# Rope high parts from ScalarE to GpSimd, and a new order of the small jobs, in a latent-attention kernel

## The chip, the cores and the metric

The kernel runs on one core of a Trainium2 chip. The metric is the time of one execution in microseconds (us), measured on the device. PE is TensorE, ACT is ScalarE, DVE is VectorE, POOL is GpSimd, and SP is SyncE, which here only issues transfers.

## The reference

Causal attention with a latent key/value of width 64 and rope, multiplied by a gate from a feed-forward network, on 2048 rows of width 256, 16 heads, all in float32:

```
xn = layernorm(x)
q = (xn @ wq) per head: q_nope (128), q_pe (64)
ckv, k_pe = split(xn @ wkv_a);  ckv = rmsnorm(ckv) * kv_norm_scale
k_nope, v = split(ckv @ wkv_b) per head
q_pe, k_pe = rope(q_pe), rope(k_pe)
s = softmax(causal((q_nope, q_pe) . (k_nope, k_pe) * 192 ** -0.5)) . v @ wo
g = silu(ffn(xn)),  ffn = down(silu(gate) * up)
out = x + s * g
```

## The kernel before

**Units.** The keys are kept in latent form (64 latent rows and 64 rope rows make one operand of 128), so the query weights are multiplied with the key weights first. The heads go in 8 pairs, A and B. A pair has 16 units (`PU`), numbered k = 0 to 15; an even unit is head A's, an odd one head B's. A unit takes two query tiles of 128 rows, one from the end and one from the start of the sequence, so that every unit has 2176 columns of scores, in three parts m = 0, 1, 2. Float32 accuracy is made of a high and a low half of each operand, three products each.

**One unit, by engine.** PE makes the scores (L623) of the next unit as soon as ACT's exponentials have freed their PSUM banks, then the products with the values (L639 to L641) of the unit two before, then the small jobs of the unit. DVE takes the row maxima (L945, L943, L948), then its part of the jobs, then the low part of one of the parts 1 and 2 (L954). ACT makes the exponentials (L806), the fp16 high parts of the probabilities (L729, out of `hl`), and between them its part of the jobs of the unit before. POOL makes the low part of part 0 and of the smaller of the parts 1 and 2 (L1113, out of `hl`) and then the steps that `POOL_OWN` and `POOL_NEXT` list for that unit. SP issues two transposing transfers per unit from `hl` to `pT` (L460 after POOL's first low part, L468 after the others). ACT may write `hl` of a unit only when the transpose of the unit two before has landed. Each engine runs its instructions in the order written.

**Small jobs.** `JOBS_BEFORE`, `JOBS_OWN` and `JOBS_NEXT` are tables written by hand: at which unit PE does which job, for the pair before (its last outputs), this pair, or the next one. ACT and DVE do their part one unit later. A query job `qA3` ... `qB1` projects one group of 512 query rows of a head (six matrix products); ACT copies 64 rope rows into `q_pe` and 64 latent rows into `Q_hi`. The groups come in the order 3, 0, 2, 1. `wqT`, `wkvT`, `wabs`, `wvo` prepare weights, `outT` transposes four normalised output tiles and `outP` multiplies them into the accumulator, two tiles to a half a or b.

**Rope.** For each group, when both heads' rows are in `q_pe` (A in partitions 0 to 63, B in 64 to 127), POOL multiplies by the cosine (step 0, into `pe`), SP swaps the halves with four transfers into `q_swap` (L454), POOL multiplies these by the sine (step 1) and adds (step 2). Then `rope_high` on ACT (L785 to L796) makes three copies: head A's rounded high part into `Q_hi`, head B's rows moved to partitions 0 to 63 in `pe_b`, head B's high part. POOL then subtracts to get the low parts (`A3lo`, `B3lo`, ...). `q_pe`, `q_swap` and `pe` have two buffers, `pe_b` one. In the setup of the first pair, DVE makes head A's low parts of two groups (`split_first`). POOL also splits the rope columns of the next pair's query weights at unit 6 (`wpe_hi`, `wpe_lo`); PE's query jobs wait for them.

**Last pair.** It prepares the feed-forward weights in place of a next pair: SP loads them after unit 6 (`load_ffn`), POOL scales them at units 8 and 9, PE transposes them (`FFN_COUNT` jobs per unit). The feed-forward network follows the loop; the last output jobs run inside it (`OUT_LAST`).

Of the kernel before, what the change touches and what calls it, by code (L numbers as in the profile page):

```python
# [127 lines left out]
JOBS_BEFORE = {0: ["outP2b"], 2: ["outT3"], 3: ["outP3a", "outP3b"]}  # L128
JOBS_OWN = {0: ["qB2"], 1: ["qA1"], 2: ["qB1"], 5: ["wvo"], 6: ["outT0"], 7: ["outP0a"], 8: ["outP0b"], 10: ["outT1"],
            11: ["outP1a", "outP1b"], 14: ["outT2"], 15: ["outP2a"]}  # L130
JOBS_NEXT = {4: ["wqT", "wkvT"], 5: ["wabs"], 7: ["qA3"], 8: ["qB3"], 9: ["qA0"], 10: ["qB0"], 15: ["qA2"]}
JOBS_FIRST = {0: ["qA2"]}
FFN_COUNT = {8: 1, 9: 2, 10: 1, 12: 2, 13: 2, 14: 1, 15: 2}

EARLY = {PU * PAIRS - 1: (0, 2), PU * PAIRS: (2, 4)}
# [93 lines left out]
def mla_gated_ffn_kernel(nc, x, wq, wkv_a, wkv_b, wo, kv_scale, gate_w, up_w, down_w, gate_s, up_s,  # L229
                         down_s, cos_in, sin_in, cosT_in, sinT_in, out):  # L230
    with ExitStack() as ctx:
# [1051 lines left out]
```

## Time and profile before

| | |
|---|---|
| median of 3 runs | 1092.98 us (1091.6 to 1100.86) |
| profiled execution | 1093.28 us, of which its span is 1091.5 us |
| busy, share of the span | PE 971.0 us (89%), DVE 739.6 (68%), ACT 790.7 (72%), POOL 716.4 (66%) |
| chain of work that ended last | PE 36%, POOL 17%, ACT 13%, issue 11%, DVE 8%, DMA 8%, SP's queue 6% |
| mean granted clock of PE | 0.953 of full speed |

The span runs from the first to the last instruction. A row of the page or of a query gives a line of the kernel, the engine, what is written from what, how often, the busy time and the mean of one; behind a bar or in brackets stands the time that the engine idled before it and what ended that. "SPq" is SP's queue. PE's ends are modelled, and a busy PE is not PE at its peak. The spans of POOL are rough.

### The profile page before, as it was taken

What the parts mean: (1) busy time and instruction counts of PE and PEld (TensorE: products, weight loads), DVE (VectorE), ACT (ScalarE), POOL (GpSimd) and SP (SyncE); (2) the same over time, 40 slices, a digit from 0 to 9 for tenths busy, and PEclk for the clock granted to TensorE, in tenths of its full rate; (3) what the DMA queues carried; (4) which work ended last, traced back from release to release, by engine and by line L of the source; (5) the groups of instructions that cost most, each with busy time, mean ns of one, the idle gap of its engine ahead of it and who ended that gap; (6) DMA issues with size and microseconds to landing.
All of it is one profiled execution on the core that took longest, in us unless ns stands there. A gap on an engine that the chain in (4) does not pass through costs nothing.

```text
span 1091.5 us, 26364 instructions
## 1 busy us (share of the span) xinstructions
PE 971.0 (89%) x10560; PEld 839.1 (77%) x10560; DVE 739.6 (68%) x1093; ACT 790.7 (72%) x1157; POOL 716.4 (66%) x514
## 2 busy tenths in 40 slices
PE   5648988999898979998989899979899997889998
PEld 5636877878787868786878787868787786777887
DVE  5747767777777767686778777877767785762134
ACT  1439887888788877888788878887888786663222
POOL 3657867696759685878487848784878576723231
PEclk7879998999999999998999999999989998899999
DMA  5019999999999989999999999998999999992001
GB/s 169 10 49 171 184 171 178 176 181 181 185 170 176 196 165 171 171 178 178 170 182 176 181 180 183 186 179 167 177 175 179 158 177 196 187 168 78 1 20 59
DMA packets 591978, 170.23 MB, mean 156 GB/s; under 512 B 574064, under 2 KB 585968, under 8 KB 591856
## 3 DMA queue, kind: packets, MB, share of 16 engines
q1 hardware_dynamic: 587376, 167.89, 86.3%
q8 instruction: 84, 1.38, 0.5%
q10 hardware_dynamic: 4480, 0.66, 0.4%
q14 instruction: 38, 0.31, 0.1%
HBM read 15.41 MB, written 2.10 MB: 16 GB/s over the span
## 4 chain that ended last, share of the span: by engine, by line
PE 36%; POOL 17%; ACT 13%; issue 11%; DVE 8%; DMA 8%; SPq 6%; ACTq 1%; POOLq 0%; DVEq 0%
PE s_ps L623 14%; PE s_ps L525 9%; POOL hl L1113 8%; ACT hl L729 6%; PE slot_ps L525 5%; POOL pe L1113 4%; ACT prob L806 4%; DMA pT<-hl 4%; SPq L468 3%; DVE part_max L945 3%; POOL q_swap L1113 3%; DVE hl L954 2%; PE o_ps L525 2%; PE o_ps L640 2%; ACT QB_hi L729 2%
## 5 line engine op out<-in xcount | busy, mean ns | idle before, releaser
L1113 POOL TENSOR_TENSOR hl<-prob,hl 128x1024 f16<-128x1024 f32 (+4 forms) x256 | 407.4, 1592 | 218.7 <-ACT hl L729 208.3
L806 ACT ACTIVATE prob<-s_ps,neg_max 128x1024 f32<-128x1024 f32 (+7 forms) x384 | 318.3, 863 | 113.7 <-DVE neg_max L948 80.3
L945 DVE TENSOR_REDUCE part_max<-s_ps 128x1 f32<-128x1024 f32 (+7 forms) x256 | 245.0, 986 | 152.5 <-PE s_ps L623 140.3
L729 ACT ACTIVATE hl<-prob 128x1024 f16<-128x1024 f32 (+7 forms) x384 | 296.4, 806 | 29.8 <-DMA pT<-hl 27.8
L639 PE MATMUL o_ps<-v,pT 128*128 128x65 f16 x2176 | 230.9, 194 | 5.3 <-DMA pT<-hl 3.9
L640 PE MATMUL o_ps<-v,pT 128*128 128x64 f16 x2176 | 231.3, 196 | 0.0
L641 PE MATMUL o_ps<-v,pT 128*128 128x65 f16 x2176 | 230.0, 193 | 0.0
L954 DVE TENSOR_TENSOR hl<-prob,hl 128x1024 f16<-128x1024 f32 (+3 forms) x128 | 170.6, 1333 | 73.8 <-ACT hl L729 72.4
L639 PEld LDWEIGHTS o_ps<-v,pT 128*128 128x128 f16 x2176 | 205.9, 97 | 6.4 <-DMA pT<-hl 4.6
L641 PEld LDWEIGHTS o_ps<-v,pT 128*128 128x128 f16 x2176 | 205.2, 100 | 0.0
L640 PEld LDWEIGHTS o_ps<-v,pT 128*128 128x128 f16 x2176 | 204.5, 98 | 0.0
L623 PE MATMUL s_ps<-K_hi,QB_hi 128*128 128x512 f32 (+3 forms) x320 | 131.4, 411 | 50.7 <-ACT prob L806 50.6
L623 PE MATMUL s_ps<-K_hi,QA_hi 128*128 128x512 f32 (+3 forms) x320 | 125.3, 392 | 20.2 <-ACT prob L806 10.9
L623 PE MATMUL s_ps<-K_lo,QB_hi 128*128 128x512 f32 (+3 forms) x320 | 123.7, 387 | 0.0
L623 PE MATMUL s_ps<-K_hi,QB_lo 128*128 128x512 f32 (+3 forms) x320 | 123.7, 386 | 0.0
L623 PE MATMUL s_ps<-K_hi,QA_lo 128*128 128x512 f32 (+3 forms) x320 | 118.0, 369 | 0.0
L623 PE MATMUL s_ps<-K_lo,QA_hi 128*128 128x512 f32 (+3 forms) x320 | 117.6, 367 | 0.0
L623 PEld LDWEIGHTS s_ps<-K_hi,QB_hi 128*128 128x128 f32 x320 | 65.0, 203 | 66.9 <-ACT prob L806 56.5
L943 DVE TENSOR_REDUCE neg_max<-s_ps 128x1 f32<-128x256 f32 (+7 forms) x128 | 96.3, 752 | 4.3 <-PE s_ps L626 2.4
L623 PEld LDWEIGHTS s_ps<-K_hi,QA_hi 128*128 128x128 f32 x320 | 61.0, 191 | 32.7 <-ACT prob L806 14.1
L1247 POOL TENSOR_TENSOR hid_lo<-hid,hid_hi 128x512 fp32r<-128x512 f32 x24 | 31.5, 1311 | 72.5 <-ACT hid_hi L729 72.5
L623 PEld LDWEIGHTS s_ps<-K_hi,QB_lo 128*128 128x128 f32 x320 | 65.4, 204 | 10.9
(182 smaller groups left out, 1919.0 us busy)
## 6 DMA issues: line engine op xcount, KB each, us to landing
q_swap<-q_pe SPq DMA_DIRECT2D x128, 64.0 KB, 2.1
pT<-hl SPq DMA_TRANSPOSE x256, 5.1
wq_sb<-in_L_attn_wq_dram SPq DMA_DIRECT2D x8, 384.0 KB, 4.2
acc<-in_L_attn_x_dram SPq DMA_DIRECT2D x4, 512.0 KB, 6.6
wo_sb<-in_L_attn_wo_dram SPq DMA_DIRECT2D x8, 256.0 KB, 4.0
x_in<-in_L_attn_x_dram SPq DMA_DIRECT2D x1, 2048.0 KB, 9.6
out_dram<-y SPq DMA_DIRECT2D x8, 256.0 KB, 2.1
wkvs<-in_L_attn_wkv_b_dram SPq DMA_DIRECT2D x8, 128.0 KB, 4.2
```

The lines of the kernel that those rows point to most:

```text
L468: sp.dma_start_transpose(pT12[:, u % 2], hl12[:, u % 2, :]).then_inc(turned12[u % 2], 16)
L525: last = nc.tensor.matmul(out_ap, a, b, start=(i == 0), stop=(i == n - 1))
L623: mm = nc.tensor.matmul(s_ps[:, b, 0:c], a[:, q], kk[:, k0 + c0:k0 + c0 + c], start=(j == 0), stop=(j == 2 and not ends))
L639: nc.tensor.matmul(whole, pT[:, b, :], v[:, kb, 0:LORA + 1], start=(m != 1 and b == 0), stop=False)
L640: nc.tensor.matmul(part, pT[:, b, :], v[:, kb, LORA + 1:VW], start=False, stop=False)
L641: last = nc.tensor.matmul(whole, pT[:, n + b, :], v[:, kb, 0:LORA + 1], start=False, stop=(m > 0 and b == n - 1))
L729: return nc.scalar.activation(dst, src, ACT.Copy)
L806: nc.scalar.activation(prob_of(u, m), score_bank(u, m), ACT.Exp, bias=neg_max[:, r:r + 1]).then_inc(exp_done, 1)
L943: nc.vector.tensor_reduce(neg_max[:, r:r + 1], src, AX.X, ALU.max, negate=True).then_inc(max_ready, 1)
L945: nc.vector.tensor_reduce(part_max[:, u % 2, m:m + 1], src, AX.X, ALU.max).then_inc(part_done, 1)
L954: nc.vector.tensor_tensor(both[:, w:2 * w], prob_of(u, m), both[:, 0:w], ALU.subtract).then_inc(lo_dve, 1)
L1113: return lambda: nc.gpsimd.tensor_tensor(dst, a, b, op)
```

## The change

High parts of the rope rows are made on POOL, as a multiplication by one, for both heads (new steps `A3hi`, `B3hi`, ...; in the setup DVE makes head A's two). ACT's `rope_high` becomes `rope_of_b`, which only moves head B's rows into `pe_b`, one unit later than before (units 4, 6, 12, 14). `pe_b` gets a second buffer; `q_pe` and `q_swap` lose theirs, so that a query copy and a swap wait for the group just before instead of the one before that. The low parts of POOL move by up to two units. The jobs are laid out anew: outT and outP of this pair one to four units later, wvo from unit 5 to 7, wkvT and wabs a unit later; outT2 of the last pair runs behind the loop. The load of wo goes from behind unit 7 to behind unit 8, that of the feed-forward weights from behind unit 6 to behind unit 4, and their scaling on POOL comes earlier too.

```diff
-JOBS_BEFORE = {0: ["outP2b"], 2: ["outT3"], 3: ["outP3a", "outP3b"]}
-JOBS_OWN = {0: ["qB2"], 1: ["qA1"], 2: ["qB1"], 5: ["wvo"], 6: ["outT0"], 7: ["outP0a"], 8: ["outP0b"], 10: ["outT1"],
-            11: ["outP1a", "outP1b"], 14: ["outT2"], 15: ["outP2a"]}
-JOBS_NEXT = {4: ["wqT", "wkvT"], 5: ["wabs"], 7: ["qA3"], 8: ["qB3"], 9: ["qA0"], 10: ["qB0"], 15: ["qA2"]}
+JOBS_BEFORE = {3: ["outP2a", "outP2b"], 4: ["outT3"], 5: ["outP3a"], 6: ["outP3b"]}
+JOBS_OWN = {0: ["qB2"], 1: ["qA1"], 2: ["qB1"], 7: ["wvo"], 8: ["outT0"], 11: ["outP0a", "outP0b"], 12: ["outT1"],
+            13: ["outP1a", "outP1b"], 14: ["outT2"]}
+JOBS_NEXT = {4: ["wqT"], 5: ["wkvT"], 6: ["wabs"], 7: ["qA3"], 8: ["qB3"], 9: ["qA0"], 10: ["qB0"], 15: ["qA2"]}
...
-FFN_COUNT = {8: 1, 9: 2, 10: 1, 12: 2, 13: 2, 14: 1, 15: 2}
+FFN_COUNT = {7: 1, 8: 1, 9: 2, 10: 2, 12: 1, 14: 2, 15: 2}
...
-OUT_LAST = {0: ("outP2a", PAIRS - 1), 1: ("outP2b", PAIRS - 1), 5: ("outT3", PAIRS - 1), 7: ("outP3a", PAIRS - 1), 8: ("outP3b", PAIRS - 1)}
+OUT_LAST = {j: (name, PAIRS - 1) for j, name in ((0, "outT2"), (1, "outP2a"), (2, "outP2b"), (5, "outT3"), (7, "outP3a"), (8, "outP3b"))}
...
+def side(h, g):
+    return [f"{h}{g}hi", f"{h}{g}lo"]
...
-    (r, 0) for r in ["B3lo"] + rope(0) + ["B0lo"]]
-POOL_NEXT = {1: ["wkvs"], 6: ["wpe_hi", "wpe_lo"], 9: rope(3)[:1], 10: rope(3)[1:], 11: ["A3lo", "B3lo"] + rope(0)[:1], 12: rope(0)[1:],
-             13: ["A0lo", "B0lo"]}
-POOL_OWN = {1: rope(2)[:1], 2: rope(2)[1:], 3: ["A2lo", "B2lo"] + rope(1)[:1], 4: rope(1)[1:], 5: ["A1lo", "B1lo"]}
-POOL_FFN = {6: ["up_zero", "up_scale_zero", "down_zero"], 8: ["up_scaled0", "up_scaled1"], 9: ["down_scaled"]}
-
-ROPE_HI_OWN, ROPE_HI_NEXT = {3: 2, 5: 1}, {11: 3, 13: 0}
+    (r, 0) for r in side("B", 3) + rope(0) + side("B", 0)]
+POOL_NEXT = {1: ["wkvs"], 6: ["wpe_hi", "wpe_lo"], 9: rope(3)[:1], 10: rope(3)[1:], 11: rope(0)[:1] + side("A", 3), 12: rope(0)[1:] + ["B3hi"],
+             13: ["B3lo"] + side("A", 0), 14: side("B", 0)}
+POOL_OWN = {1: rope(2)[:1], 2: rope(2)[1:], 3: rope(1)[:1] + side("A", 2), 4: rope(1)[1:] + ["B2hi"], 5: ["B2lo"] + side("A", 1), 6: side("B", 1)}
+POOL_FFN = {4: ["up_zero", "up_scale_zero", "down_zero"], 6: ["up_scaled0"], 7: ["up_scaled1"], 8: ["down_scaled"]}
+
+ROPE_B_OWN, ROPE_B_NEXT = {4: 2, 6: 1}, {12: 3, 14: 0}
...
-        q_pe = ab("q_pe", [P, 2, BANK])
-        q_swap = ab("q_swap", [P, 2, BANK])
+        q_pe = ab("q_pe", [P, BANK])
+        q_swap = ab("q_swap", [P, BANK])
         pe = ab("pe", [P, 2, BANK])
-        pe_b = ab("pe_b", [LORA, BANK])
+        pe_b = ab("pe_b", [LORA, 2, BANK])
...
-                if n >= 2:
-                    before = GROUP_ORDER[(n - 2) % NG], (n - 2) // NG
+                if n >= 1:
+                    before = GROUP_ORDER[(n - 1) % NG], (n - 1) // NG
                     sp.wait_ge(pool_done, POOL.after((f"rope{before[0]}.2", before[1])))
...
-                if pair < PAIRS - 1 and k == 7:
+                if pair < PAIRS - 1 and k == 8:
                     sp.wait_ge(slot_ready, after("ready", ("wvo", pair)))
                     load_wo(pair + 1)
-                if pair == PAIRS - 1 and k == 6:
+                if pair == PAIRS - 1 and k == 4:
                     load_ffn()
...
-                    if n >= 2:
-                        before = GROUP_ORDER[(n - 2) % NG], (n - 2) // NG
-                        act.wait_ge(swapped, 64 * (n - 1))
+                    if n >= 1:
+                        before = GROUP_ORDER[(n - 1) % NG], (n - 1) // NG
+                        act.wait_ge(swapped, 64 * n)
                         act.wait_ge(pool_done, POOL.after((f"rope{before[0]}.0", before[1])))
...
-            def rope_high(g, pair):
+            def rope_of_b(g, pair):
 
                 n = group_no(g, pair)
                 act.wait_ge(pool_done, POOL.after((f"rope{g}.2", pair)))
-                if n >= 1:
-                    before = GROUP_ORDER[(n - 1) % NG], (n - 1) // NG
+                if n >= 2:
+                    before = GROUP_ORDER[(n - 2) % NG], (n - 2) // NG
                     act.wait_ge(pool_done, POOL.after((f"B{before[0]}lo", before[1])))
-                if pair > 0:
-                    act.wait_ge(scores_ready, queries_free(1, g, pair))
-                copy(queries(Q_hi, 0, g)[0:ROPE, :], pe[0:ROPE, n % 2, :])
-                copy(pe_b[:], pe[ROPE:P, n % 2, :])
-                copy(queries(Q_hi, 1, g)[0:ROPE, :], pe[ROPE:P, n % 2, :]).then_inc(rope_hi, 1)
+                copy(pe_b[:, n % 2, :], pe[ROPE:P, n % 2, :]).then_inc(rope_b, 1)
...
-                dve.wait_ge(rope_hi, group_no(g, 0) + 1)
+                dve.wait_ge(pool_done, POOL.after((f"rope{g}.2", 0)))
+                then_wait(nc.vector.tensor_copy(hi, src))
                 nc.vector.tensor_tensor(lo, src, f32(hi), ALU.subtract).then_inc(queries_split, 1)
...
-                run((name, pair), tt(lo, src, hi.bitcast(F32), ALU.subtract), (rope_hi, n + 1))
+                if name.endswith("hi"):
+                    free = ((scores_ready, queries_free(head, g, pair)),) if pair > 0 else ()
+                    added = ((rope_b, n + 1),) if head else ()
+                    run((name, pair), tt(hi, src, ones[0:ROPE, :].to_broadcast([ROPE, BANK]), ALU.mult), *free, *added)
+                else:
+                    run((name, pair), tt(lo, src, hi.bitcast(F32), ALU.subtract))
```

## Rows read from the trace of the kernel before

**Rows 1.** Busy time by stretch: units 2-8, 9-10, 11-15, 0-1.

```profile
core 0: us, PE busy (x) PEld busy (x) DVE busy (x) ACT busy (x) POOL busy (x), PEclk, DMA share, GB/s
538.96:586.10 47.14, 43.61 (x533) 37.92 (x530) 36.81 (x54) 41.29 (x63) 39.47 (x27) 1.00 1.07 179
586.10:599.47 13.37, 13.37 (x158) 11.72 (x156) 10.58 (x17) 11.64 (x16) 7.36 (x5) 1.00 0.99 187
599.47:634.77 35.30, 29.78 (x385) 25.22 (x384) 26.14 (x35) 28.32 (x40) 29.65 (x20) 1.00 1.10 183
634.77:649.14 14.37, 14.07 (x159) 12.08 (x156) 10.33 (x16) 11.42 (x16) 5.69 (x5) 1.00 0.93 172
sum 110.18, PE 100.83 PEld 86.94 DVE 83.86 ACT 92.66 POOL 82.17; mean PE 25.21 PEld 21.73 DVE 20.97 ACT 23.16 POOL 20.54
```

**Rows 2.** Waits: us in total, times, longest us.

```profile
ACT QA_hi L729 <- POOL pe L1113: 28.4, 17, 5.2
ACT hl L729 <- DMA pT<-hl: 27.8, 18, 5.3
```

**Rows 3.** Instruction groups by shape, ACT: busy us, mean ns, idle before.

```profile
L729 ACT ACTIVATE QA_hi<-pe 64x512 fp32r<-64x512 f32 x32 | 20.2, 631 | 28.8 <-POOL pe L1113 28.4
```

**Rows 4.** The same view, POOL.

```profile
L1113 POOL TENSOR_TENSOR hl<-prob,hl 128x1024 f16<-128x1024 f32 x128 | 274.9, 2148 | 141.9 <-ACT hl L729 135.6
L1113 POOL TENSOR_TENSOR QA_lo<-pe,QA_hi 64x512 fp32r<-64x512 f32 x30 | 49.3, 1643 | 2.3
...
L1113 POOL TENSOR_TENSOR wkvs<-wkvs,scale_sb 64x512 f32<-64x512 f32 x8 | 8.3, 1035 | 16.6 <-ACT hl L729 10.4 <-issue 5.8 <-POOL pe L1113 0.3
```

**Rows 5.** Timeline of POOL, units 2 to 6: start us, duration us, idle before.

```profile
544.46 3.62 POOL L1113 TENSOR_TENSOR hl<-prob,hl 128x1024 f16<-128x1024 f32 x2
...
569.16 1.21 POOL L1113 TENSOR_TENSOR hl<-prob,hl 128x384 f16<-128x384 f32 x1 [1.03 <-ACT hl L729]
570.44 1.29 POOL L1113 TENSOR_TENSOR QA_lo<-pe,QA_hi 64x512 fp32r<-64x512 f32 x1
...
577.79 0.73 POOL L1113 TENSOR_TENSOR wc_lo<-wq_sb,wc_hi 128x256 fp32r<-128x256 f32 x1
```

**Rows 6.** Timeline of PE, unit 7: outP0a, then qA3, then the next scores.

```profile
580.33 0.36 PE L525 MATMUL slot_ps<-wvo_hi,oT_hi 128*128 128x256 f32 x1
...
581.12 0.40 PE L525 MATMUL slot_ps<-xT_hi,wc_hi 128*128 128x512 f32 x1
...
582.50 0.39 PE L623 MATMUL s_ps<-K_hi,QB_hi 128*128 128x512 f32 x1
```

**Rows 7.** Timeline of SP's queue, units 8 to 14.

```profile
587.74 3.00 SPq L460 DMA_TRANSPOSE pT<-hl  x1
...
593.43 2.88 SPq L454 DMA_DIRECT2D q_swap<-q_pe  x4
...
628.34 3.15 SPq L460 DMA_TRANSPOSE pT<-hl  x1
```

**Rows 8.** DMA issues: count, KB each, median us from issue to landing.

```profile
q_swap<-q_pe SPq DMA_DIRECT2D x128, 64.0 KB, 2.1
```

**Rows 9.** Timeline of ACT, unit 10: the copy of qA0's rope rows.

```profile
596.98 0.58 ACT L729 ACTIVATE q_pe<-slot_ps 64x512 f32<-64x512 f32 x1
```

**Rows 10.** Timeline of ACT, last pair: first exponentials of units 11 and 15.

```profile
943.39 1.60 ACT L806 ACTIVATE prob<-s_ps,neg_max 128x1024 f32<-128x1024 f32 x2
...
965.87 1.38 ACT L806 ACTIVATE prob<-s_ps,neg_max 128x1024 f32<-128x1024 f32 x2
```

**Rows 11.** Tile QA_lo: duration ns min/median/max, first and last start us.

```profile
L1113 POOL TENSOR_TENSOR QA_lo<-pe,QA_hi x30: 1275/1297/2225, 105.2 to 904.8; 64x512 fp32r<-64x512 f32 x30
```

**Rows 12.** Timeline of SP's queue, last pair: first and last load of load_ffn.

```profile
915.89 0.58 SPq L430 DMA_DIRECT2D up_raw<-in_L_ffn_gate_w_dram  x1
...
921.84 0.47 SPq L438 DMA_DIRECT2D down_scale<-in_L_ffn_down_s_dram  x1
```

**Rows 13.** Timeline of POOL in the setup.

```profile
65.47 1.26 POOL L1113 TENSOR_TENSOR q_swap<-q_swap,sinT 128x512 f32<-128x512 f32 x1 [1.33 <-DMA q_swap<-q_pe]
```

More of the change, by code:

```diff
@@ L358, in mla_gated_ffn_kernel @@
         queries_split = sem("queries_split")
-        swapped, rope_hi = sem("swapped"), sem("rope_hi")
+        swapped, rope_b = sem("swapped"), sem("rope_b")
         scores_ready, part_done, max_ready = sem("scores_ready"), sem("part_done"), sem("max_ready")
@@ L453, in swap @@
                     a, b = slice(i * half, (i + 1) * half), slice((i ^ 1) * half, (i ^ 1) * half + half)
-                    sp.dma_start(q_swap[a, n % 2, :], q_pe[b, n % 2, :]).then_inc(swapped, 16)
+                    sp.dma_start(q_swap[a, :], q_pe[b, :]).then_inc(swapped, 16)
             def turn_first(u):
@@ L748, in prep_job @@
                     n = group_no(g, pair)
-                    if n >= 2:
-                        before = GROUP_ORDER[(n - 2) % NG], (n - 2) // NG
-                        act.wait_ge(swapped, 64 * (n - 1))
+                    if n >= 1:
+                        before = GROUP_ORDER[(n - 1) % NG], (n - 1) // NG
+                        act.wait_ge(swapped, 64 * n)
                         act.wait_ge(pool_done, POOL.after((f"rope{before[0]}.0", before[1])))
-                    copy(q_pe[h * ROPE:(h + 1) * ROPE, n % 2, :], ps[0:ROPE, :])
+                    copy(q_pe[h * ROPE:(h + 1) * ROPE, :], ps[0:ROPE, :])
                     if pair > 0:
@@ L830, in _ @@
                 if name == ("qA0", 0):
-                    rope_high(3, 0)
-            rope_high(0, 0)
+                    rope_of_b(3, 0)
+            rope_of_b(0, 0)
             for u in range(NU + 1):
@@ L842, in _ @@
                     pair, k = divmod(u, PU)
-                    if k in ROPE_HI_OWN:
-                        rope_high(ROPE_HI_OWN[k], pair)
-                    if k in ROPE_HI_NEXT and pair < PAIRS - 1:
-                        rope_high(ROPE_HI_NEXT[k], pair + 1)
+                    if k in ROPE_B_OWN:
+                        rope_of_b(ROPE_B_OWN[k], pair)
+                    if k in ROPE_B_NEXT and pair < PAIRS - 1:
+                        rope_of_b(ROPE_B_NEXT[k], pair + 1)
                     prob_high(u, 1)
@@ L1135, in rope_step @@
                     done = ((queries_split, n - 1),) if 2 <= n < 4 else ()
-                    run((name, pair), tt(turned, q_pe[:, n % 2, :], cosT[:, query_cols(g)], ALU.mult), (hi_done, after("hi", (f"qB{g}", pair))),
+                    run((name, pair), tt(turned, q_pe[:], cosT[:, query_cols(g)], ALU.mult), (hi_done, after("hi", (f"qB{g}", pair))),
                         (tables_loaded[g], 32), *done)
                 elif i == 1:
-                    run((name, pair), tt(q_swap[:, n % 2, :], q_swap[:, n % 2, :], sinT[:, query_cols(g)], ALU.mult), (swapped, 64 * (n + 1)))
+                    run((name, pair), tt(q_swap[:], q_swap[:], sinT[:, query_cols(g)], ALU.mult), (swapped, 64 * (n + 1)))
                 else:
-                    run((name, pair), tt(turned, turned, q_swap[:, n % 2, :], ALU.add))
+                    run((name, pair), tt(turned, turned, q_swap[:], ALU.add))
             def split_step(name, pair):
@@ L1231, in _ @@
             rotate_key(3)
-            split_step("B3lo", 0)
+            for name in side("B", 3):
+                split_step(name, 0)
             for name in rope(0):
                 rope_step(name, 0)
-            split_step("B0lo", 0)
+            for name in side("B", 0):
+                split_step(name, 0)
             for u in range(NU):
```

4 lines of the change are left out of this document (2 added, 2 removed).

## Prediction, written before the changed kernel ran

> **What bounds the kernel now.** I read the busy time by stretch first, then the waits, then the timelines of POOL, PE and SP where these pointed.
>
> The main loop runs 8 pairs of heads of 16 units each. The pair that I cut into stretches, from unit 2 to the next pair's unit 2, takes 110.18 us [rows 1]; each stretch begins with a unit's first exponential. In it no engine is full: PE is busy 100.83, ACT 92.66, DVE 83.86, POOL 82.17 (PE's ends are modelled, so it is less full than it looks). The bound changes from stretch to stretch, and the reader should see in the four rows where POOL and ACT stand close to the length and where they don't. In units 2 to 8 POOL is busy 39.47 of 47.14; in units 9 and 10 PE is busy throughout; in units 11 to 15 POOL is busy 29.65 and ACT 28.32 of 35.30; in units 0 and 1 PE is busy 14.07 of 14.37 and POOL only 5.69. The units with rope work are thus limited by the row of POOL steps and ACT copies, those with query jobs by PE.
>
> The waits say how the rope work holds ACT: it stood 28.4 us in front of the first rope copy until POOL had turned the rows, and 27.8 us in front of high parts of the probabilities until a transpose, issued by SP, had landed [rows 2]. Both queues in front of ACT, POOL's and SP's, are therefore near their limits too, and this decides what relief of ACT is worth.
>
> **The change, part by part.**
>
> *ACT's copies.* Of three copies per group two go: 64 copies of 0.63 us, 40 us in all, 5.0 per pair [rows 3]. The third now asks for a rope sum that POOL finished almost two units earlier, so the wait of 28.4 us should go too. All of this counts only where ACT is what the next unit waits for.
>
> *POOL's steps.* For them POOL runs 62 more steps (the two of head A in the setup go to DVE), eight per pair. No row shows a 64x512 rounding multiplication with a broadcast operand. The nearest is the scaling of wkvs, 64x512 with one broadcast operand, at 1.04 us. A lower bound is nothing (a step that falls into idle time), an upper one is 1.64, the mean of the low part of head A with two full operands [rows 4]. I take 1.04, and 0.07 us for the gap between steps, which the timeline shows (569.16 + 1.21 to 570.44) [rows 5]: 1.11 per step, 8.9 per pair.
>
> Units 2 to 8: POOL is the chain here. From the first step of unit 2 at 544.46 to the last split of the rope weights at 578.52 (577.79 + 0.73) it takes 34.06 us, of which it idles about twice 1.03 for ACT's high part (one of the two stands in the rows) [rows 5]. ACT's relief removes that idling, the four added steps cost 4.4: 34.1 - 2.1 + 4.4 = 36.4, so the weights are ready at 580.9. PE's first query job needs them, and it started at 581.12 [rows 6]. So what ACT gains here POOL takes back: **0** for this stretch. Its bounds are +2.1 (steps at nothing, ACT's idling gone) and -2.4 (steps at 1.64).
>
> Units 9 and 10: q_pe and q_swap lose their second buffer. ACT's copy of head A's rows of the next group now waits until the swap before has landed. SP issued the four swaps of group 3 from 593.43 to 596.31, the last 0.7 us before its end, and a swap lands 2.1 us after its issue [rows 7, 8]: 597.7. ACT copied at 596.98 [rows 9]. That is a wait of 0.7, and one more issue (the load of wo is moved from unit 7 to unit 8, straight in front of this swap) adds 0.7: 1.4. What queues behind it on ACT is the copy into Q_hi, two high parts of probabilities and the next exponential, for which PE waits. ACT is busy 11.64 of 13.37 us in these two units [rows 1], so about 0.4 of the 1.4 falls into its slack: **-1.0**. Bounds: 0 and -2.5 (SP later by half a transpose of 3.0 us [rows 7]).
>
> Units 11 to 15: ACT loses four copies, 2.5 us, and its waits for the rope sum. In the last pair, which has no rope work for a next pair, the four units 11 to 14 took 965.87 - 943.39 = 22.48 us, 5.62 each [rows 10]. Five such units and the query job of unit 11 (582.50 - 581.12 = 1.38 on PE [rows 6]) make 29.5, against 35.30. But POOL's 29.65 us of work grow by four steps to 34.1. POOL may run about 2 us into unit 0, where it has time; so I take 32.2, nearer to POOL's figure than to ACT's: **+3.1**. SP's queue is a third limit: from 587.74 to 628.34 it issues six units and two swaps without a pause [rows 7], 40.6 us. Bounds: 0 (SP sets the pace) and +5.8.
>
> Units 0 and 1: the two halves of outP2 leave them for unit 3. PE spent 581.12 - 580.33 = 0.79 us on such a half [rows 6], and PE sets the pace here: +1.58. The buffer wait of group 1 in unit 2 is the same as above without the extra issue, 0.7, of which about half is ACT's slack: **+1.2**. Bounds: 0 and +1.6.
>
> One of the rules of the Trainium skill speaks against the price of 1.04. In the rows the same step of POOL, the low part of head A, takes 1.30 at the median and 2.23 at the most [rows 11]: something holds POOL for up to 0.93 us. The Trainium skill (SBUF — State Buffer, Who interferes with whom) says that a VectorE instruction with two SBUF inputs and a GpSimd instruction that reads SBUF exclude each other for their whole length; VectorE's low part of the probabilities is of that kind, one per unit. By the rule an added step could cost as much as the longest row, and the sum would come out slower (a rival below, priced from rows alone); by the median row nothing changes. The median decides for me because VectorE still has one such instruction per unit, so the collisions that are there now don't multiply.
>
> *The other jobs.* Moving outT, outP, wvo, wkvT and wabs changes no amount of work; their ACT copies leave the rope units and their PE parts land in units of 5 to 6 us. I cost them at nothing beyond the 0.79 above: the cover is PE's idle time in the rope units (29.78 busy of 35.30 [rows 1]). Without it each half of outP costs 0.79.
>
> *The last pair.* The ten loads of the feed-forward weights hold SP from 915.89 to 922.31, 6.4 us [rows 12], now behind unit 4 instead of unit 6. There the next transpose waits for POOL's 2.15 us step [rows 4] in any case, so some 2.5 of the 6.4 are covered: **+2.5** (0 to 6).
>
> *The setup.* POOL's added step for head B fits into its idle 1.33 us before the swapped rows land [rows 13]; the second one replaces two ACT copies of 0.63. Nothing; 1 us if the cover is gone. outT2 of the last pair moves behind the loop, where its work is the same.
>
> **The sum.** Per pair 0 - 1.0 + 3.1 + 1.2 = 3.3. Seven of the eight pairs have this whole pattern: 23.1, and 2.5 for the last. The profiled execution took 1093.28 us (0.3 above the median of the runs): 1093.3 - 25.6 = **1068 us**.
>
> **The rivals.**
>
> *POOL takes more than ACT gives* (slower). One mechanism: added steps are held as the dearest of today are. At 1.64 instead of 1.04 eight of them cost 4.8 more per pair, -1.5 net, 11 over seven pairs, less 2.5: 1101. It decides from 1.04 + 3.3/8 = 1.45 us per step on. For it: units 2 to 8, where POOL has no time left, and the mean of 1.64. Against it: in units 3 and 5, where POOL is tightest, the low part of head A takes 1.29 [rows 5], near its median [rows 11].
>
> *SP's queue sets the pace of units 11 to 15* (no change). The transposes run through without a pause [rows 7], so ACT would meet the landing instead of POOL: the +3.1 falls away, 0.2 per pair, 1.4 + 2.5 less: 1089. For it: the 27.8 us that ACT waits for landings. Against it: SP idles elsewhere and ACT's lead of two units can carry some of it.
>
> *POOL's steps vanish in idle time and ACT's relief counts in full* (much faster): +2.1, 0, +4.5 (half of the way from 3.1 to its bound, since SP's queue stays) and +1.2 make 7.8 per pair, 54.6 in seven, and 2.5: 1036. For it: POOL idles 28.0 us per pair (110.18 - 82.17). Against it: that time lies in units 0, 1 and 7 to 10.
>
> **How the numbers follow.** The forecast has 0.50 (3.3 per pair, give or take 1.9, about half of the way to its bounds: 1055 to 1082), POOL's rival 0.15, SP's 0.20, the large gain 0.15. A change of 1% (11 us) is about what a measurement of this kernel can tell from none. Faster by more than that are the forecast, but for 0.02 of it at its upper end, and the large gain: 0.63. Within 1% lie SP's rival and that 0.02: 0.22. Slower: 0.15. The range takes in SP's rival and reaches to POOL's at 1.64 on one side and nearly to the large gain on the other, 1040 to 1101; it leaves out about half of each outer rival, 0.15.
>
> **What would show it.** ACT's wait for the rope sum is gone, its busy time is down by 40; a wait of ACT's q_pe copy for the swap appears, near 1 us, twice per pair; POOL's busy time is up by 62 x 1.04 = 64 us. The steps are wrong in turn if the added POOL steps are longer than 1.45; if units 2 to 8 are shorter than 45.5 us or longer than 49; if units 11 to 15 stay at 35; if units 0 and 1 don't lose 1.2. The forecast is wrong as a whole if ACT waits longer for transposes than it waited for the rope sum.

## The result, and the profile after

The changed kernel takes 1089.91 us (median of 16 runs, 1086.86 to 1096.22), the kernel before 1093.61 beside it: a ratio of 0.9964, with a 95% interval of 0.9947 to 0.9981. 1068 was forecast, 25 us faster; about 4 came. The profiled execution took 1087.01 us, its span 1085.2.

From the page of the changed kernel, the busy time by engine and the chain that ended last:

```profile
PE 965.5 (89%) x10560; PEld 829.1 (76%) x10560; DVE 758.7 (70%) x1095; ACT 757.9 (70%) x1093; POOL 793.0 (73%) x576
...
POOL 34%; PE 30%; SPq 9%; DMA 9%; issue 6%; DVE 6%; ACT 5%; ACTq 1%; POOLq 0%
```

ACT lost 32.8 us of work (40 forecast) and POOL gained 76.6 (64 forecast). On the chain POOL doubled, from 17% to 34%, and ACT fell from 13% to 5%. The four stretches of [rows 1] in the same pair, busy time by stretch:

```profile
533.28:582.84 49.56, 44.34 (x526) 37.88 (x523) 35.58 (x53) 38.60 (x58) 44.14 (x31) 1.00 1.00 174
582.84:598.39 15.55, 15.45 (x190) 13.37 (x188) 12.15 (x17) 12.24 (x17) 9.01 (x7) 1.00 1.05 188
598.39:633.74 35.35, 30.31 (x363) 25.55 (x362) 27.25 (x36) 26.32 (x36) 33.46 (x24) 0.95 1.06 183
633.74:646.00 12.26, 12.26 (x148) 10.50 (x145) 9.71 (x15) 11.42 (x17) 4.72 (x4) 1.00 1.06 182
```

Units 2 to 8 are longer (49.56 against 47.14) and POOL is busy 44.14 in them instead of 39.47; units 9 and 10 are longer too; units 0 and 1 are shorter. One pair is not enough to compare: in the kernel before pairs 2 to 7 took 109.8 to 114.3 us, that of [rows 1] 110.18, and the changed pair shown here, 112.72, was the second longest of its run. So the table below takes means over pairs 2 to 7, between the first exponentials of the same units, read off the timelines of ACT. Each row is one profiled execution; as the pairs of one execution scatter, a difference under about 1 us between two rows says little. From its third line on it holds the experiments, which are told further down.

| us per pair | units 2-8 | 9-10 | 11-15 | 0-1 | pair | ratio of the times |
|---|---|---|---|---|---|---|
| before | 47.75 | 13.37 | 36.42 | 14.33 | 111.87 | 1 |
| changed | 50.39 | 15.21 | 33.56 | 12.51 | 111.67 | 0.9964 |
| changed, high parts back on ACT | 46.26 | 15.47 | 34.40 | 12.25 | 108.38 | 0.9727 |
| before, new job tables alone | 49.80 | 13.60 | 34.69 | 12.25 | 110.34 | 0.9842 |
| before, ACT's copies a unit later | 46.53 | 13.45 | 36.42 | 14.42 | 110.82 | 0.9919 |
| before, rope part alone | 49.40 | 14.74 | 33.85 | 14.50 | 112.50 | 1.0048 |
| changed, added steps cut short | 46.48 | 15.42 | 34.32 | 12.43 | 108.66 | 0.9672 |
| changed, added steps twice | 58.02 | 13.68 | 34.62 | 14.84 | 121.16 | 1.0589 |
| changed, two buffers of q_pe | 49.90 | 13.66 | 35.23 | 12.39 | 111.19 | 0.9900 |
| changed, rope weights first | 49.05 | 17.25 | 34.01 | 12.42 | 112.74 | 0.9952 |
| changed, both patches | 47.60 | 13.96 | 37.28 | 12.75 | 111.59 | 0.9893 |
| spread, high parts on POOL | 48.25 | 14.62 | 34.65 | 12.58 | 110.10 | 0.9799 |
| spread, high parts on ACT | 46.48 | 13.60 | 34.34 | 12.25 | 106.67 | 0.9622 |
| spread, high parts on DVE | 46.63 | 13.57 | 33.49 | 12.25 | 105.93 | 0.9609 |

The waits of the changed kernel (in all, times, longest):

```profile
POOL hl L1114 <- ACT hl L733: 120.1, 79, 8.3
ACT hl L733 <- DMA pT<-hl: 76.5, 60, 8.2
ACT prob L806 <- DVE neg_max L948: 44.2, 40, 7.8
ACT q_pe L733 <- DMA q_swap<-q_pe: 26.4, 13, 4.1
PE slot_ps L529 <- POOL wc_lo L1114: 12.8, 7, 3.1
```

The 28.4 us in front of the rope copy are gone. In their place ACT stands 26.4 in front of its copies into q_pe, and 76.5 instead of 27.8 in front of the landing of transposes [rows 2]; PE waits for the rope weights seven times, once per pair. POOL's groups by form, which answer to [rows 4], and the low part that DVE makes:

```profile
L1114 POOL TENSOR_TENSOR hl<-prob,hl 128x1024 f16<-128x1024 f32 x128 | 285.4, 2230 | 75.0 <-ACT hl L733 67.8
...
L1114 POOL TENSOR_TENSOR QA_lo<-pe,QA_hi 64x512 fp32r<-64x512 f32 x30 | 40.8, 1359 | 2.4
...
L1114 POOL TENSOR_TENSOR QB_hi<-pe_b,ones 64x512 fp32r<-64x512 f32 x32 | 34.4, 1074 | 3.2 <-ACT pe_b L733 0.8
L1114 POOL TENSOR_TENSOR QA_hi<-pe,ones 64x512 fp32r<-64x512 f32 x30 | 33.2, 1107 | 2.4
...
L954 DVE TENSOR_TENSOR hl<-prob,hl 128x1024 f16<-128x1024 f32 (+3 forms) x128 | 190.1, 1485 | 37.9 <-ACT hl L733 36.4
```

The added steps took 1.07 and 1.11 us, 67.6 in all, about the price that the forecast gave them. What changed is the cover, the idle time into which work can fall: in front of POOL's largest step it went from 141.9 to 75.0 us.

### The profile page after: what moved, and what is told of

Same layout as the page of the kernel before. It is cut to its first block, busy times and chain, and to the rows that moved or that the text cites. A ratio compares the mean times of both kernels' runs of the same rounds, so it can differ in the third digit from the quotient of the medians.

```text
span 1085.2 us, 26363 instructions
## 1 busy us (share of the span) xinstructions
PE 965.5 (89%) x10560; PEld 829.1 (76%) x10560; DVE 758.7 (70%) x1095; ACT 757.9 (70%) x1093; POOL 793.0 (73%) x576
## 4 chain that ended last, share of the span: by engine, by line
POOL 34%; PE 30%; SPq 9%; DMA 9%; issue 6%; DVE 6%; ACT 5%; ACTq 1%; POOLq 0%
POOL hl L1114 16%; PE s_ps L529 10%; PE s_ps L627 9%; DMA pT<-hl 5%; SPq L472 5%; PE slot_ps L529 4%; POOL pe L1114 4%; POOL q_swap L1114 3%; SPq L464 3%; POOL QB_lo L1114 2%; POOL QA_lo L1114 2%; ACT hl L733 2%; POOL QB_hi L1114 2%; POOL QA_hi L1114 2%; DMA q_swap<-q_pe 2%
## 5 line engine op out<-in xcount | busy, mean ns | idle before, releaser
L1114 POOL TENSOR_TENSOR hl<-prob,hl 128x1024 f16<-128x1024 f32 (+4 forms) x256 | 417.5, 1631 | 134.0 <-ACT hl L733 120.1
L733 ACT ACTIVATE hl<-prob 128x1024 f16<-128x1024 f32 (+7 forms) x384 | 296.3, 804 | 79.2 <-DMA pT<-hl 76.5
L954 DVE TENSOR_TENSOR hl<-prob,hl 128x1024 f16<-128x1024 f32 (+3 forms) x128 | 190.1, 1485 | 37.9 <-ACT hl L733 36.4
L627 PE MATMUL s_ps<-K_hi,QA_hi 128*128 128x512 f32 (+3 forms) x320 | 130.2, 407 | 47.5 <-ACT prob L806 39.5
L627 PE MATMUL s_ps<-K_hi,QB_hi 128*128 128x512 f32 (+3 forms) x320 | 123.4, 386 | 5.8 <-ACT prob L806 5.5
L627 PE MATMUL s_ps<-K_lo,QB_hi 128*128 128x512 f32 (+3 forms) x320 | 117.3, 367 | 0.0
L627 PE MATMUL s_ps<-K_hi,QB_lo 128*128 128x512 f32 (+3 forms) x320 | 117.3, 367 | 0.0
L627 PEld LDWEIGHTS s_ps<-K_hi,QB_hi 128*128 128x128 f32 x320 | 61.2, 191 | 17.4 <-ACT prob L806 8.1
L627 PEld LDWEIGHTS s_ps<-K_hi,QA_lo 128*128 128x128 f32 x320 | 63.1, 197 | 10.4
```

Of the source, the lines that this page charges most:

```text
L627: mm = nc.tensor.matmul(s_ps[:, b, 0:c], a[:, q], kk[:, k0 + c0:k0 + c0 + c], start=(j == 0), stop=(j == 2 and not ends))
L733: return nc.scalar.activation(dst, src, ACT.Copy)
L954: nc.vector.tensor_tensor(both[:, w:2 * w], prob_of(u, m), both[:, 0:w], ALU.subtract).then_inc(lo_dve, 1)
L1114: return lambda: nc.gpsimd.tensor_tensor(dst, a, b, op)
```

## The experiments

Two theories stood at first for where the gain of ACT's relief went: POOL's added steps took it, or SP's queue did, in whose landings ACT now waits. A third held the single buffers for the cause.

**Patches around the steps on POOL.** Three runs mend the waits of the changed kernel one by one. The first gives q_pe its second buffer back, the second puts the rope weights ahead of the last split of group 1 in unit 6, the third does both.

```diff
-        q_pe = ab("q_pe", [P, BANK])
+        q_pe = ab("q_pe", [P, 2, BANK])
...
+    elif k == 6:
+        steps = [(name, pair + 1) for name in POOL_NEXT.get(k, ())] + steps
```

> The changed kernel with two buffers of q_pe again (q_swap keeps one). Three theories of where the gain of units 11 to 15 and 0 to 1 (together 4.7 us per pair) was given back. BUFFER: ACT's wait for the swap in units 2 and 10 (26.4 us, 13 times) is the loss; then that wait is gone, units 2 and 10 fall from 9.4 and 8.1 to about 6.5 us, and the kernel is some 20 to 26 us faster than the changed one, near 1066. POOL: its row of steps in units 2 to 8 is the loss; then the wait goes but the next units become longer, gain at most 8 us, 1082 to 1090. SP: the queue that issues transposes and swaps sets the pace; then ACT's wait for landed transposes (76.5 us) takes up what the wait for the swap gave, gain at most 8 us as well, and SP's queue idles less.

> The changed kernel with POOL's two weight steps (wpe_hi, wpe_lo) ahead of B1hi and B1lo in unit 6, so that PE's first query job gets its weights some 2.3 us earlier. POOL: unit 8 falls from 9.2 to about 7.3 us, PE's wait of 12.8 us for these weights is gone, 8 to 14 us faster than the changed kernel. BUFFER and SP: what unit 8 gains comes back as a longer wait for the swap in unit 10 or for transposes; at most 4 us.

> Both edits together: two buffers of q_pe and the weight steps first. If BUFFER and POOL each hold a part of the loss, their gains add: 30 us or more, near 1058. If SP sets the pace, the two together give less than 12 us, about 1078 or more.

Ratios to before: 0.99 (0.9866 to 0.9933), 0.9952 (0.9931 to 0.9974) and 0.9893 (0.9871 to 0.9916). Each of the waits goes, and little comes of it: some 7 us for the buffer, 1 for the weights (within the intervals), 8 for both, where 20 to 26, 8 to 14 and 30 would have spoken for the buffers and POOL. With the second buffer ACT's wait for transposes grew instead, from 76.5 to 112.8 us, and to 126.0 with both. With the weights first it stayed at 77.3; there units 2 to 8 became 1.3 shorter per pair and units 9 and 10 2.0 longer, and ACT's wait in front of q_pe went from 26.4 to 35.7 us. At this point SP's queue looked like the cause.

**The steps of POOL spread.** Both patches, and B2hi, B2lo and the pair B1hi, B1lo each a unit later.

```diff
-POOL_OWN = {1: rope(2)[:1], 2: rope(2)[1:], 3: rope(1)[:1] + side("A", 2), 4: rope(1)[1:] + ["B2hi"], 5: ["B2lo"] + side("A", 1), 6: side("B", 1)}
+POOL_OWN = {1: rope(2)[:1], 2: rope(2)[1:], 3: rope(1)[:1] + side("A", 2), 4: rope(1)[1:], 5: side("A", 1) + ["B2hi"], 6: ["B2lo"], 7: side("B", 1)}
```

> As e3_both, and POOL's high and low steps of units 4 to 6 spread over units 5 to 7 (A1 and B2hi in unit 5, B2lo in 6, B1 in 7), where POOL has time. POOL: units 2 to 8 get another 2 to 3 us shorter per pair, 15 us in all beyond e3_both. SP or BUFFER: no change beyond e3_both, within 4 us.

0.9799 (0.9757 to 0.9841), 1077.22 us: some 10 us less than with both patches alone, though not one transfer was taken from SP. So it mattered where POOL's steps stand. But the gain did not come in units 2 to 8, where the expectation had it (48.25 against 47.60), but in units 11 to 15 (34.65 against 37.28).

**One swap transfer in place of four**, in the spread version and in the kernel before. Both leave out the exchange of the halves:

```diff
-                for i in range(4):
-                    a, b = slice(i * half, (i + 1) * half), slice((i ^ 1) * half, (i ^ 1) * half + half)
-                    sp.dma_start(q_swap[a, :], q_pe[b, n % 2, :]).then_inc(swapped, 16)
+                sp.dma_start(q_swap[:], q_pe[:, n % 2, :]).then_inc(swapped, 16)
```

> The spread version (q_pe with two buffers, steps of POOL spread) with the four swap transfers of a group replaced by one transfer of all 128 partitions. The exchange of the halves is left out, the bytes moved and the waits stay the same. SP then issues one transfer instead of four per group: three issues of about 0.7 us less, 2.1 us per group, 8.4 us per pair. SP-queue theory (the issue time of SP's queue sets the pace): 3 to 5 us less per pair, 1044 to 1055 us, and ACT's wait for the landing of transposes falls from 106 to under 60 us. Data theory (not the issues, but the time that the transposed bytes take to land): within 6 us of the spread version's 1077, since the bytes are the same. POOL theory (POOL's row of steps sets the pace): 1070 or above, with POOL's waits for ACT unchanged.

> The kernel before, with the same single swap transfer in place of four (the exchange of the halves is left out). SP-queue theory for the kernel before: ACT's waits for a transpose behind a swap (about 17 us in the six middle pairs) go, 10 to 20 us less than before. Theory that ACT and POOL set the pace of the kernel before and SP only that of the changed one: within 5 us of before.

0.9741 (0.9702 to 0.978) and 0.9934 (0.9899 to 0.9969): 6 us in the first, which the intervals do not tell from none, and 7 in the second, where ACT's wait for transposes fell from 27.8 to 7.5. This is far from the 22 to 33 that the theory of SP's queue asked for in the first and just below its 10 to 20 in the second. Of the spread version's wait of 106.2 us for transposes this stays:

```profile
ACT hl L733 <- DMA pT<-hl: 89.0, 75, 7.8
```

SP's queue costs a few us in the kernel before and perhaps as much in the spread version. That it is not what ate the gain is shown further down, by versions that keep all of its transfers.

**The added steps made twice, and cut short.** The second cuts them to 8 columns in all pairs but the first and leaves out the rest of these high parts.

```diff
 def side(h, g):
-    return [f"{h}{g}hi", f"{h}{g}lo"]
+    return [f"{h}{g}hx", f"{h}{g}hi", f"{h}{g}lo"]
...
-                    run((name, pair), tt(hi, src, ones[0:ROPE, :].to_broadcast([ROPE, BANK]), ALU.mult), *free, *added)
+                    c = BANK if pair == 0 else 8
+                    run((name, pair), tt(hi[:, 0:c], src[:, 0:c], ones[0:ROPE, :].to_broadcast([ROPE, c]), ALU.mult), *free, *added)
```

> The changed kernel with each added high step of POOL made twice: 62 more steps of about 1.1 us, 68 us of POOL, 8.9 us per pair. POOL theory (the added steps are what ate the gain): 40 to 60 us slower than the changed kernel. SP-queue theory: the steps lie beside the wait for SP, less than 25 us slower. If it is 25 to 40, both share.

> The changed kernel, with the added high steps of POOL cut to 8 of their 512 columns in pairs 2 to 8 (the rest of these high parts is left out); order, waits and ACT's relief stay. POOL loses 56 steps of about 1.1 us, less what 8 columns still take, say 50 us. If the steps stand on the path in full, as the doubled ones did: 35 to 50 us faster than the changed kernel, 1040 to 1055, which is about what ACT's relief would give if it cost nothing. If only SP's queue sets the pace once POOL is relieved: at most 15 us faster.

Twice: 1.0589 (1.0546 to 1.0632), 68 us more than the changed kernel; POOL's busy time grew by 72.3, so nearly all of it counted (40 to 60 was expected). From the waits and the busy row of that run:

```profile
PE slot_ps L529 <- POOL wc_lo L1114: 38.5, 7, 5.9
...
PE 990.8 (86%) x10560; PEld 847.3 (73%) x10560; DVE 749.3 (65%) x1095; ACT 761.0 (66%) x1093; POOL 865.3 (75%) x638
```

7.6 of the 9.5 us per pair fall into units 2 to 8, where half of the steps stand. Cut short: 0.9672 (0.9636 to 0.9708), 32 us less than the changed kernel (35 to 50 was expected) while POOL lost 57.4 (735.6 busy). The first layer of added steps thus counts 32/57.4 = 0.56, the next one 68/72.3 = 0.94. Again units 2 to 8 hold it: 46.48 instead of 50.39.

**Each part alone.** The new tables in the kernel before (with the place of the load of wo, without the earlier load and scaling of the feed-forward weights, for which the last pair gets a table of its own), and the rope part in it. The cut shows the first:

```diff
-JOBS_BEFORE = {0: ["outP2b"], 2: ["outT3"], 3: ["outP3a", "outP3b"]}
+JOBS_BEFORE = {3: ["outP2a", "outP2b"], 4: ["outT3"], 5: ["outP3a"], 6: ["outP3b"]}
...
-                if pair < PAIRS - 1 and k == 7:
+                if pair < PAIRS - 1 and k == 8:
```

> The kernel before with the new order of the jobs alone; the rope high parts stay on ACT, with all buffers and steps of POOL as before. If the shortening of units 0 and 1 (1.8 us per pair in the changed kernel) comes from the two halves of outP2 alone and is kept: 8 to 15 us less than before. If SP's queue takes it back: within 5 us of before. If the moved jobs themselves lengthen units 2 to 10 (there the changed kernel lost 4.4 us per pair): 10 us slower or more.

> The rope part of the change alone: high parts on POOL, q_pe and q_swap with one buffer; the jobs, the loads and the work for the last pair stand as before. If the two parts add up (the job tables alone gave a ratio of 0.984 to before, the whole change 0.996): 10 to 15 us slower than before, about 1106. If the new order of the jobs is what harms the rope part (the queues of unit 8): within 4 us of before, or faster.

The tables alone give 0.9842 (0.9802 to 0.9881), 17 us less than before; the rope part alone 1.0048 (1.0022 to 1.0075), 5 us more, between what its two theories asked for. The change is thus a good part and a bad one. The two don't simply add up: together they came 8 us worse than their product (0.9964 against 0.9889).

**Who makes the high parts.** The spread layout (with both patches) and the low parts a unit behind the high ones, once with a cast on DVE, once with ACT's three copies in the place of `rope_of_b`:

```diff
+HI_OWN, HI_NEXT = {3: (0, 2), 4: (1, 2), 5: (0, 1), 6: (1, 1)}, {11: (0, 3), 12: (1, 3), 13: (0, 0), 14: (1, 0)}
...
+                nc.vector.tensor_copy(queries(Q_hi, head, g)[0:ROPE, :], src).then_inc(rope_hi, 1)
```

> The new job tables, q_pe with two buffers, the rope weights first in unit 6, and the high parts of the loop made by DVE with a cast (0.41 us each in the setup of the changed kernel), behind the last row maximum of the unit. POOL keeps the low parts alone, a unit after them. POOL theory (the added steps ate ACT's relief): 64 us off POOL, 25 us onto DVE, 1045 to 1065, below both the spread version (1077) and the job tables alone (1078). SP theory: 1070 to 1080, ACT waiting longer for transposes.

> The same layout as the version with DVE, but ACT makes the three copies again, a unit later than before (behind the jobs of units 4, 6, 12, 14), so that it no longer waits for the rope sum. 40 us on ACT instead of 25 on DVE. If the load on ACT matters in the rope units: 10 to 20 us slower than the version with DVE, near the job tables alone (1078). If only ACT's wait for the rope sum mattered and not its copies: within 5 us of the version with DVE.

DVE: 0.9609 (0.9559 to 0.9659), 1050.3 us; ACT: 0.9622 (0.9592 to 0.9653), 1051.94. The intervals overlap: 37 us of copies on ACT cost no more than 45 us of casts on DVE. With the high parts on POOL the nearest layout, the spread version, stood at 0.9799, some 2% dearer. Both versions beat the kernel before and the changed one by about 40 us.

**The engine alone, in the changed kernel, and the wait alone, in the kernel before.** The first puts back one thing: in `rope_of_b` ACT makes the three copies again, and POOL only the low parts, no earlier than these (head A's thus a unit later). The second moves the copies of the kernel before by one unit, and the low parts behind them; as unit 6 then holds low parts too, the rope weights are split ahead of these.

```diff
+                copy(queries(Q_hi, 0, g)[0:ROPE, :], pe[0:ROPE, n % 2, :])
                 copy(pe_b[:, n % 2, :], pe[ROPE:P, n % 2, :]).then_inc(rope_b, 1)
+                copy(queries(Q_hi, 1, g)[0:ROPE, :], pe[ROPE:P, n % 2, :]).then_inc(rope_hi, 1)
...
-ROPE_HI_OWN, ROPE_HI_NEXT = {3: 2, 5: 1}, {11: 3, 13: 0}
+ROPE_HI_OWN, ROPE_HI_NEXT = {4: 2, 6: 1}, {12: 3, 14: 0}
```

> The changed kernel with one thing put back: ACT makes the three copies of a group again, in the place where the changed kernel only moves head B's rows (units 4, 6, 12, 14); POOL makes the low parts alone, no earlier than these copies. Job tables, one buffer of q_pe and q_swap, and the place of the rope weights stay as in the changed kernel. If the steps moved to POOL ate the gain: 20 to 32 us faster than the changed kernel, 1058 to 1070, though ACT works 40 us more. If the order and the buffers ate it: within 8 us of the changed kernel.

> The kernel before with its three ACT copies one unit later (units 4, 6, 12, 14) and POOL's low parts behind them, nothing else: tables and buffers as before. If what could be gained was ACT's wait for the rope sum (28 us) and not its copies: 10 to 25 us faster than before. If ACT's copies themselves were the price: within 5 us of before.

Back on ACT: 1064.17 us, 0.9727 (0.9688 to 0.9767), 26 us less than the changed kernel, with POOL 73.6 us less busy and ACT 29.0 more. PE was busy 6.5 us less (its granted clock 0.973 against 0.960), so a faster PE does not make up the 26. Its busy row, and its waits that answer to those of the changed kernel:

```profile
PE 959.0 (90%) x10560; PEld 821.8 (77%) x10560; DVE 736.7 (69%) x1095; ACT 786.9 (74%) x1153; POOL 719.4 (68%) x516
...
POOL hl L1120 <- ACT hl L733: 179.7, 113, 8.5
ACT hl L733 <- DMA pT<-hl: 57.3, 53, 7.1
ACT q_pe L733 <- DMA q_swap<-q_pe: 19.4, 12, 3.0
```

With tables, buffers and SP's transfers unchanged, POOL has half again as much idle time in front of its low parts (179.7 us against 120.1), PE's wait for the rope weights is gone, and ACT waits 57.3 instead of 76.5 for transposes. The later copies alone give 0.9919 (0.9884 to 0.9954), 9 us, just under the 10 to 25 expected, although the wait for the rope sum is gone outside the setup; its row is

```profile
ACT QA_hi L731 <- POOL pe L1115: 9.8, 2, 5.4
```

The whole change can now be put together from runs: the new tables alone took 17 us off, ACT's later copies alone 9, both (with the single buffers) 30, and the high parts on POOL put 26 back on.

## Why the prediction was wrong

Pairs 2 to 7 became 0.2 us shorter each where 3.3 were forecast, the pair before them 3.8 and the last one, from its unit 2 to its last high part, 2.6; what lies outside these became 1.3 longer. That makes the 6.3 us by which the profiled spans differ. By stretch, as a gain per pair:

| us per pair | forecast | measured | |
|---|---|---|---|
| units 2-8 | 0 | -2.6 | missed |
| units 9-10 | -1.0 | -1.8 | undersized |
| units 11-15 | +3.1 | +2.9 | right in size |
| units 0-1 | +1.2 | +1.8 | undersized |
| last pair, once | +2.5 | +2.6 | right in size, by luck |

**Units 2 to 8: 0.** This is the step that failed: 0 was forecast, -2.6 measured. It took POOL as the chain and priced the four steps well, but set them off against ACT's relief and let the rope weights come just in time for PE, as if 2.3 us more on POOL had no other taker than PE's first query job. From the timeline of POOL in the changed kernel, units 2 to 6, to be read beside [rows 5]:

```profile
539.75 2.15 POOL L1114 TENSOR_TENSOR hl<-prob,hl 128x1024 f16<-128x1024 f32 x1
542.48 1.21 POOL L1114 TENSOR_TENSOR hl<-prob,hl 128x256 f16<-128x256 f32 x1 [0.58 <-ACT hl L733]
...
551.58 1.03 POOL L1114 TENSOR_TENSOR QA_hi<-pe,ones 64x512 fp32r<-64x512 f32 x1
...
567.99 1.74 POOL L1114 TENSOR_TENSOR QA_lo<-pe,QA_hi 64x512 fp32r<-64x512 f32 x1
...
573.27 1.03 POOL L1114 TENSOR_TENSOR QB_hi<-pe_b,ones 64x512 fp32r<-64x512 f32 x1
574.39 1.73 POOL L1114 TENSOR_TENSOR QB_lo<-pe_b,QB_hi 64x512 fp32r<-64x512 f32 x1
...
576.88 0.72 POOL L1114 TENSOR_TENSOR wc_lo<-wq_sb,wc_hi 128x256 fp32r<-128x256 f32 x1
```

The weights were forecast at 580.9, that is 41.9 us after the unit's start at 538.96. They came at 577.60 - 533.28 = 44.3. Of the 2.4 between, the row of steps took 37.85 instead of 36.4 (two low parts of 1.74 and 1.73 instead of 1.28, and one wait of 0.58), and it began 1.0 later (6.47 us after the unit's start instead of 5.50). PE stood in front of them:

```profile
577.75 0.47 PE L529 MATMUL slot_ps<-xT_hi,wc_hi 128*128 128x512 f32 x1 [2.33 <-POOL wc_lo L1114]
```

This wait is only a part of it. Putting the weights first took it away and brought back 1.3 of the 2.6, but units 9 and 10 grew by 2.0.

The runs price the stretch. Making the high parts on POOL costs 50.39 - 46.26 = 4.1 in it, and 3.9 against the steps cut short in their places (46.48): nearly all of the four steps of 1.1. All the rest of the change gains 47.75 - 46.26 = 1.5. Forecast were 4.4 for the steps, 2.1 of relief, and 2.3 of slack in front of PE's query job that wasn't there. The 1.5 is itself not a plain sum: ACT's later copies gain 1.2 alone, and the new tables alone lose 2.1 in these units.

In units 11 to 15 the same four steps cost nothing (33.56 against 34.40 with ACT), as the forecast had it. This holds for the changed kernel only: with both patches units 2 to 8 fall to 47.60 with all of POOL's steps in them, and units 11 to 15 grow to 37.28, where ACT then waits 6.9 us per pair for transposes instead of 3.4. What stays is the price per pair: 3.3 us for the high parts on POOL in the changed kernel (111.67 against 108.38), 3.4 in the spread layout (110.10 against 106.67).

**Units 9 and 10, and the buffer wait.** The mechanism was right, the term too small. In unit 10 ACT waited 1.4 us per pair over pairs 2 to 7, as forecast, but the 0.4 of slack was not there: with the second buffer these units take 13.66, so the single one costs 1.6 here. In unit 2 the wait was 2.4 where 0.7 was forecast, and it had been booked under units 0 and 1, which it does not touch; giving the buffer back shortened units 2 to 8 by 0.5 only. ACT's copies in units 2 and 10 of one pair, from its timeline, and SP's queue ahead of the first:

```profile
539.86 0.60 ACT L733 ACTIVATE q_pe<-slot_ps 64x512 f32<-64x512 f32 x1 [3.25 <-DMA q_swap<-q_pe]
...
595.89 0.59 ACT L733 ACTIVATE q_pe<-slot_ps 64x512 f32<-64x512 f32 x1 [1.31 <-DMA q_swap<-q_pe]
```

```profile
533.98 0.80 SPq L422 DMA_DIRECT2D wq_sb<-in_L_attn_wq_dram  x1
534.84 0.52 SPq L423 DMA_DIRECT2D wkvs<-in_L_attn_wkv_b_dram  x1
535.45 2.44 SPq L458 DMA_DIRECT2D q_swap<-q_pe  x4
```

The forecast counted the load of wo ahead of the swap in unit 10, and missed the two weight loads, 1.3 us, that already stood ahead of the one in unit 2.

**Units 11 to 15 and units 0 and 1** came out near their size. The tables alone give 1.7 and 2.1 of these gains, and the rope part alone 2.6 in units 11 to 15 and none in units 0 and 1. The two halves of outP2 are the only jobs that the tables take out of units 15, 0 and 1, so they stand as the reason for the gain of units 0 and 1. That of units 11 to 15 has two sources that overlap: 1.7 and 2.6 alone, 2.9 together. This overlap of 1.4 is more than the 0.7 per pair that the parts lose by being put together, as in units 2 to 8 they come 1.1 better than their sum.

**The last pair** took 2.6 less, as forecast, but not by the forecast's mechanism. The ten loads still held the transposes behind them: ACT stood 5.3 us in front of the next landing in the kernel before and 8.2 in the changed one, and the unit with this wait took 13.7 and 14.5 us.

```profile
928.90 1.06 ACT L729 ACTIVATE hl<-prob 128x1024 f16<-128x1024 f32 x1 [5.34 <-DMA pT<-hl]
```

```profile
912.35 1.06 ACT L733 ACTIVATE hl<-prob 128x1024 f16<-128x1024 f32 x1 [8.17 <-DMA pT<-hl]
```

The tables alone, which leave the loads behind unit 6, took 1.7 less. So the right size of this term is luck.

**The rivals.** The time is that of the rival in which SP's queue sets the pace (1089), and that the range held it is due to this rival. That is luck, as its mechanism did not happen: units 11 to 15 did shorten, and with all of SP's transfers kept, versions run at 1050 and 1064. The rival in which POOL takes more than ACT gives had the right engine and the wrong reason. A step did not come to the 1.45 us from which it was to decide; it stayed at 1.1 and still cost more than the relief was worth. The forecast's sign for trouble, ACT waiting longer for transposes than for the rope sum, was seen (76.5 against 28.4). It is a poor sign: the version with the high parts back on ACT shows it too (57.3), and so do the two fastest (87.0 and 61.1).

**The rule that was set aside.** The added steps themselves stayed at the lower price: 1.07 and 1.11 us, against 1.64. Their neighbours grew: DVE's low part from 1333 to 1485 ns, and POOL's largest step from 2148 [rows 4] to 2230. With the high parts back on ACT DVE's stood at 1299, with the steps made twice at 1392, so the number of POOL's steps alone does not set it. DVE's rows in the kernel before and in the changed kernel with the high parts on ACT:

```profile
L954 DVE TENSOR_TENSOR hl<-prob,hl 128x1024 f16<-128x1024 f32 (+3 forms) x128 | 170.6, 1333 | 73.8 <-ACT hl L729 72.4
```

```profile
L960 DVE TENSOR_TENSOR hl<-prob,hl 128x1024 f16<-128x1024 f32 (+3 forms) x128 | 166.3, 1299 | 56.4 <-ACT hl L733 54.6
```

The timelines show the hold-up one by one. Two low parts of DVE in the changed kernel, beside the steps of POOL above:

```profile
567.09 1.51 DVE L954 TENSOR_TENSOR hl<-prob,hl 128x640 f16<-128x640 f32 x1
...
573.81 1.18 DVE L954 TENSOR_TENSOR hl<-prob,hl 128x640 f16<-128x640 f32 x1
```

The second began while POOL made a high part (573.27 + 1.03 = 574.30) and ended at 574.99, 0.69 after it; undisturbed, this shape takes 0.83. POOL's low part began at 574.39, while DVE's ran, and ended 1.13 after DVE's (576.12), where 1.28 is its whole undisturbed length. So each stood until the other's instruction was done, and the two low parts of 1.74 and 1.73 are explained. In the whole changed kernel 83 of DVE's 128 low parts took over 0.1 us longer than the shortest of their shape. Each of these began while an instruction of POOL ran, and ended a fixed time after that one's end: 0.68 us for 640 columns, 0.81 for 768, 0.95 for 896 and 1.08 for 1024, within 0.01.

The rule of the Trainium skill (SBUF — State Buffer, Who interferes with whom) is that such a DVE instruction and a GpSimd instruction that reads SBUF shut each other out, so that the one that comes second waits until the first is done. The trace agrees. The reason for which the forecast set it aside does not: the collisions did multiply, from 49 low parts of DVE to 83. Its price for the added steps held all the same, since they had a small share in these: eight of the 83 had met an added step, which cost DVE 3.5 us, and the added steps lost 3.5 us themselves. The others met POOL's other steps. How much of the 26 us they carry is not separated; 60 low parts are held with the high parts back on ACT.

What stays open is why the gains of the two parts overlap in units 11 to 15, and which wait carries the price of POOL's steps from one stretch to another.

## What to carry to other kernels

Price a moved step stage by stage on the engine that receives it: in units where that engine's row of steps runs nearly without a gap the step can count almost in full (here 4.1 of 4.4 us), however cheap it looks. Don't count the slack in front of one waiting engine as cover when other engines wait for the same row. When an engine waits for a producer, first try to ask for the result one unit later; here ACT's later copies with the new tables took the kernel to 0.9727. Moving the copies off ACT on top of that lost 26 us on POOL, and in the spread layout changed nothing that can be measured on DVE. Run the parts of a mixed change by themselves: here one gave 17 us and the other lost 5.

## What the runs showed of the hardware

The price of a copy depends on what POOL does when it begins. DVE's cast of 64x512 took 414 ns in the setup, and 660 and 849 on average in the loop (rows of the version with the high parts on DVE, group by form):

```profile
L1034 DVE CAST QB_hi<-pe_b 64x512 fp32r<-64x512 f32 x30 | 25.5, 849 | 0.0
...
L1034 DVE CAST QA_hi<-pe 64x512 fp32r<-64x512 f32 x30 | 19.8, 660 | 0.0
...
L1021 DVE CAST QA_hi<-pe 64x512 fp32r<-64x512 f32 x2 | 0.8, 414 | 6.5 <-POOL pe L1134 6.5
```

The averages hide two cases. Of these 62 casts 19 took 0.41 to 0.42 us. Each of the other 43 took 0.49 to 2.14 us, began while an instruction of POOL ran, and ended 0.28 us after that one's end. One of them, and the step of POOL that it met (581.46 + 1.30 = 582.76, and 583.04 for the cast):

```profile
581.64 1.40 DVE L1034 CAST QA_hi<-pe 64x512 fp32r<-64x512 f32 x1
```

```profile
581.46 1.30 POOL L1134 TENSOR_TENSOR pe<-q_pe,cosT 128x512 f32<-128x512 f32 x1
```

POOL's high step grew likewise when it was doubled, from 1107 to 1237 ns for head A.
